# ScalarE seeds four of the closing sums in PSUM, and one conditioning tile is computed in another bank around the first low-rank products

## The chip, the cores and the metric

The kernel runs on one core of a Trainium2 chip. The time is device microseconds of one execution; the figure used for a kernel is the median of its runs. A profile is one further execution, recorded by the hardware profiler, whose time differs a little from the median.

## What is computed

The input has 1024 tokens of 512 numbers (32 sequences of 32 tokens). A conditioning layer makes `xt` out of `x`: a dense 512 x 512 product with a bias, and for each sequence a low-rank product with two matrices (rank 16) picked out of a table by the sequence's slot. A mixture of experts then runs on `xt`: a router gives each token two of 16 experts, each expert is a gated feed-forward layer (512 to 128 to 512), and a shared feed-forward layer (512 to 256 to 512) takes every token. The output is `x` plus all of that.

```python
base_out = jnp.einsum('bti,oi->bto', x, W) + b
lora_h = jnp.einsum('bti,bir->btr', x, A)             # A, Bm: of the sequence's slot
xt = base_out + jnp.einsum('btr,bro->bto', lora_h, Bm) * SCALING
...
y, _ = jax.lax.scan(step, jnp.zeros_like(xt), (ew1, eb1, ew2, eb2, ew3, eb3, gate.T))
z = jax.nn.silu(xt @ sw1 + sb1) * (xt @ sw2 + sb2) @ sw3 + sb3
return x + (y + z).reshape(shape)
```

## The kernel before, in words

The tokens are 8 tiles of 128 rows. There is no scheduler: each engine has its own program, written out by hand, which it works through strictly in order, and semaphores tie the engines together. PSUM is used as eight named banks of 128 x 512 float32.

**The conditioning stage** (from the start to about 46 us) makes the tiles of `xt`. A product of two float32 matrices is made as three products of rounded halves (`product`, high x high, high x low, low x high), so one tile takes 4 x 3 = 12 TensorE instructions of 512 columns, written `cond_w(i, first, last)` over chunks `first` to `last` of the four. The low-rank part goes in groups `g` of two tiles: TensorE turns the gathered rows (`turn_lora(g)`), ScalarE copies the turned block out (`loraA_sb`), TensorE multiplies (`lora_h(g)`), VectorE masks, ScalarE and VectorE split the result into halves (`lhT_h`, `lhT_l`), and `cond_lora(g)` adds six instructions onto the two tiles' banks. VectorE's `add_cond(i)` then adds the bias and writes the tile into `xt_ring`, and TensorE turns it (`turn_xt(i)`) for the router and for the shared layer.

The tokens `x` come in already transposed, in five chunks: chunk 0 is tile 0, chunk 1 tile 1, chunk 2 tiles 2 and 3, chunk 3 tiles 4 and 5, chunk 4 tiles 6 and 7. ScalarE rounds a chunk (`hi_xT`, tile `xT_h`), VectorE makes the rest (`lo_xT`, tile `xT_l`), and `cond_w(i, 0, ...)` waits for both (semaphore `xT_done`). The order of ScalarE's work in the first round (`i = 0`) is: `loraA_sb` of group 1 (it waits for `turn_lora(1)`), `loraB_h`, `xtT_whole` and `xtT_h` of tile 0, then `xT_h` of chunk 3.

`cond_bank(i)` says which bank a tile is summed in: three banks (0, 1, 7) in turn, so tile 3 shares bank 0 with tile 0, and `cond_w(3, 0, ...)` waits until VectorE has read tile 0.

**The middle** (46 to 130 us) is the shared layer's first half, the routing, and a loop over blocks of 128 routed tokens: gather, two products with the expert's weights, a third product, a scatter of the 128 result rows into the DRAM tensor `y_rows`.

**The closing stage** (from about 130 us). Of each token's two expert rows, the one from the lower expert is read back first (`low_sb`, semaphore `low_in`), the other in four loads of two tiles (`high_in`). For each tile TensorE makes the shared layer's second half in a bank (`shared_down`, six instructions, and `expert_bias`, one), and VectorE adds three things onto the tile's row block of `x`: the low rows times their gate (`add_low`), the high rows times theirs (`add_high`), and the bank (`add_shared`). For tiles 5 and 6 TensorE adds the low rows instead, as a product with a diagonal matrix of gates that ScalarE makes (`diag`, line 1358). The last tile is made in two halves of 256 columns. ScalarE's queue issues the output's stores as VectorE finishes the tiles (`acc_done`).

Of the kernel before, what the change touches and what calls it, by code (L numbers as in the profile page):

```python
# [10 lines left out]
ALU = mybir.AluOpType  # L11
ACT = mybir.ActivationFunctionType
AX = mybir.AxisListType

P = 128
SEQS, SEQ_LEN, DIM = 32, 32, 512
T = SEQS * SEQ_LEN
TILES = T // P
KC = DIM // P
# [15 lines left out]
HALF = T // 2  # L35
XCHUNKS = GROUPS_L + 1
WARM_UP = 10
LOW_ON_PE = (5, 6)
HALVES = (slice(0, DIM // 2), slice(DIM // 2, DIM))
STACK = 96  # L40
BIG = 3.0e38
# [19 lines left out]
def program(nc, x, xT, seq_slot, condWT, cond_b, lora, router_w, router_b, router_bias,  # L61
# [5 lines left out]
    with ExitStack() as ctx:  # L67
# [3 lines left out]
        def sem(name):  # L71
            return ctx.enter_context(nc.semaphore(name))

        bank = [ctx.enter_context(nc.psum_tensor(f"bank{i}", [P, 512], F32)) for i in range(8)]
# [25 lines left out]
        def at(kib, name, shape, dt=F32):  # L100
            return nc.alloc_sbuf_tensor_at(name, shape, dt, offset=arena_at + kib * 1024)
# [5 lines left out]
                    for g in range(GROUPS_L)]  # L107
        w12_sb = at(0, "w12_sb", [P, E * W12])
        low_sb = at(0, "low_sb", [P, UPPER_W12 + 2 * TILES * DIM])
        diag = at(104, "diag", [P, len(LOW_ON_PE), P])  # L110

        condW_split = at(64, "condW_h", [P, KC, DIM], F32R), at(72, "condW_l", [P, KC, DIM], F32R)
        xT_raw = at(80, "xT_raw01", [P, 2, 2, KC, P])
# [39 lines left out]
        ident = sb("ident", [P, P])  # L153
# [105 lines left out]
        y_done, y_copied = sem("y_done"), sem("y_copied")  # L259
        y_scattered = [sem(f"y_scattered{s}") for s in range(Y_RING)]  # L260
        shared_done = sem("shared_done")
        diag_ready = sem("diag_ready")
        low_in = sem("low_in")
        high_in = [sem(f"high_in{n}") for n in range(TILES // 2)]
        acc_done, out_stored = sem("acc_done"), sem("out_stored")
# [14 lines left out]
        def sums(i):  # L280
            return x_sb[:, i, :]

        def cond_bank(i):
            return bank[(0, 1, 7)[i % 3]]

        def hidden_bank(u, m):
            return bank[((7, 0), (2, 3), (1, 5), (7, 6))[u][m]]
# [7 lines left out]
        def shared_bank(i):  # L295
            return bank[(7, 0, 1, 2, 3, 4, 5, 6)[i]]

        def low_tiles(first, i, n=1):
            return low_sb[:, bass.ds(first + i * DIM, n * DIM)]

        def low_at(eng):
            return eng.value_load(eid[0:1, LOW_AT:LOW_AT + 1], min_val=0, max_val=UPPER_W12)
# [204 lines left out]
        def _(act):  # L507
# [179 lines left out]
            drained(act, left, drain)  # L687


            for n, i in enumerate(LOW_ON_PE):  # L690
                act.activation(diag[:, n, :], ident[:], ACT.Copy, scale=val[:, 0, i:i + 1]).then_inc(diag_ready, 1)

            for n in range(TILES - 1):
                act.wait_ge(acc_done, n + 1)
# [7 lines left out]
        def _(dve):  # L702
# [305 lines left out]
            def add(i, ins):  # L1008
                made[0] += 1
                added[i] = made[0]  # L1010
                ins.then_inc(dve_step, 1)

            def add_low(i):
                add(i, dve.scalar_tensor_tensor(out=sums(i), in0=low_tiles(first, i), scalar=val[:, 0, i:i + 1],
                                                in1=sums(i), op0=ALU.mult, op1=ALU.add))

            def add_high(i):
                dve.wait_ge(high_in[i // 2], 16)
                if i in added:
                    dve.wait_ge(dve_step, added[i])  # L1020
                add(i, dve.scalar_tensor_tensor(out=sums(i), in0=low_tiles(first, TILES + i), scalar=val[:, 1, i:i + 1],  # L1021
                                                in1=sums(i), op0=ALU.mult, op1=ALU.add))

            def add_shared(i, where=slice(0, DIM), half=0):
                dve.wait_ge(shared_done, i + 1 + half)
                dve.wait_ge(dve_step, added[i])
                dve.tensor_tensor(sums(i)[:, where], sums(i)[:, where], shared_bank(0 if half else i)[:, where], ALU.add).then_inc(acc_done, 1)

            dve.wait_ge(low_in, 16 * TILES // 2)
            add_low(0)  # L1030
            add_low(1)
            add_high(0)
            add_high(1)
            add_shared(0)
            add_low(2)
            add_shared(1)
            add_high(2)
            add_low(3)
            add_shared(2)
            add_high(3)  # L1040
            add_low(4)
            add_shared(3)
            add_high(4)
            add_low(7)
            add_shared(4)
            add_high(5)
            add_shared(5)
            add_high(7)
            add_high(6)
            add_shared(6)  # L1050
            for h, half in enumerate(HALVES):
                add_shared(TILES - 1, half, h)

# [2 lines left out]
        def _(pe):  # L1056
# [31 lines left out]
            def cond_w(i, first, last):  # L1088
                if i == 0 and first == KC // 2:
                    pe.wait_ge(xT_done, 1)  # L1090
                if first == 0:
                    pe.wait_ge(xT_done, i + 1 if i < 2 else i // 2 + 2)
                    if i >= 3:
                        pe.wait_ge(xt_ready, i - 2)
                for k in range(first, last):
                    if i == 0:
                        pe.wait_ge(condW_done, k + 1)
                    product(cond_bank(i)[:], xT_tile(k, i), [part[:, k, :] for part in condW_split],
                            start=(k == 0), stop=False)
# [20 lines left out]
            def cond_lora(g):  # L1120

                pe.wait_ge(lhT_done, g + 1)
                pe.wait_ge(loraB_done, g + 1)
                for n, (p, q) in enumerate(((0, 0), (0, 1), (1, 0))):
                    for i in range(2 * g, 2 * g + 2):
                        rows = slice(i % 2 * P // 2, (i % 2 + 1) * P // 2)
                        mm = pe.matmul(cond_bank(i)[:], lhT_split[p][rows, 0:P], loraB_split[q][rows, g % 2, :],  # L1127
                                       start=False, stop=(n == 2))
                        if n == 2:
                            mm.then_inc(cond_done, 1)  # L1130
# [8 lines left out]

            def logits_turned(q):  # L1140
                pe.wait_ge(xt_whole, 2 * q + 2)
                if q >= 1:
                    pe.wait_ge(shifted, q)
                for i in range(2):
                    for k in range(KC):
                        mm = pe.matmul(bank[6][k * COLS:(k + 1) * COLS, i * P:(i + 1) * P],  # L1146
                                       rw_split[:, k].rearrange("p m e -> p (m e)").bitcast(F32), xtT_whole[i][:, k, :],
                                       start=True, stop=True)
                mm.then_inc(lgT_done, 1)
# [40 lines left out]
            for i in range(TILES):  # L1190
                g = i // 2 + 1
                if i == 0:
                    cond_w(2, KC // 2, KC)
                if i % 2 == 0:
                    cond_lora(i // 2)
                if 0 < i < TILES - 2:
                    cond_w(i + 2, KC // 2, KC)
                if i == TILES - 2:
                    pe.wait_ge(sw12_done, 2)
                if i >= TILES - 2:  # L1200

                    shared_up(0, (0,), (i - TILES + 2) * KC // 2, (i - TILES + 3) * KC // 2)
                if i % 2 == 0 and i >= 2:
                    logits_turned((i - 2) // 2)
                if i % 2 == 0 and g < GROUPS_L:
                    turn_lora(g)
                if i % 2 == 1 and g < GROUPS_L:
                    lora_h(g)
                turn_xt(i)
                if i + 3 < TILES:  # L1210
                    cond_w(i + 3, 0, KC // 2)
                if i == 1:
                    pe.wait_ge(rw_done, 1)
                if i % 2 == 0 and i >= 2:
                    logits((i - 2) // 2)
# [122 lines left out]
            def sum_bank(i, cols):  # L1338
                return shared_bank(0 if cols == HALVES[1] else i)[:, cols]

            def shared_down(i, cols, fresh=True):
                for c in range(IC):
                    product(sum_bank(i, cols), [part[:, c, i * P:(i + 1) * P] for part in hsT_split],
                            [part[:, c, cols] for part in sw3_split], start=(fresh and c == 0), stop=False)

            def expert_bias(i, cols, last=True):
                return pe.matmul(sum_bank(i, cols), gateT[:, i * P:(i + 1) * P], b3s_split[:, cols], start=False, stop=last)

            for i in range(TILES - 1):
                if shared_bank(i) in (bank[5], bank[6]):  # L1350
                    pe.wait_ge(acc_done, 1)
                shared_down(i, slice(0, DIM))
                mm = expert_bias(i, slice(0, DIM), last=(i not in LOW_ON_PE))
                if i in LOW_ON_PE:
                    n = LOW_ON_PE.index(i)
                    pe.wait_ge(diag_ready, n + 1)
                    pe.wait_ge(low_in, 16 * TILES // 2)
                    mm = pe.matmul(shared_bank(i)[:], diag[:, n, :], low_tiles(first, i), start=False, stop=True)
                mm.then_inc(shared_done, 1)
            for cols in HALVES:  # L1360
                shared_down(TILES - 1, cols)
                expert_bias(TILES - 1, cols).then_inc(shared_done, 1)
# [49 lines left out]
```

## Time and profile before

| | us |
|---|---|
| median of 3 runs (149.95 to 150.14) | 150.02 |
| the profiled execution | 150.29 |
| its span, first to last instruction | 148.5 |
| TensorE (PE) busy | 140.6 |
| VectorE (DVE) busy | 90.7 |
| ScalarE (ACT) busy | 71.1 |
| GpSimd (POOL) busy | 51.5 |

The span is the stretch in which the profiler saw instructions of the program; some 1.8 us lie around it. A busy share is a mean over stages that have different limits, so each stage is read by itself. Times of rows count from the start of the span. The clock granted to TensorE is at its upper level throughout.

### The profile page before, as it was taken

The page shows a single profiled execution, that of the slowest core. Times are in us where ns is not written, and L with a number is a line of the kernel's source. Part 1 is how long each engine was busy: PE and PEld are TensorE (multiplying, and loading weights), DVE is VectorE, ACT ScalarE, POOL GpSimd, SP SyncE. Part 2 cuts the span into 40 slices and gives each one's busy share as a digit, 9 for nine tenths or more (in the row PEclk, how much of TensorE's full clock was granted, in tenths as well). Part 3 has the DMA queues.
Part 4 walks back from the last instruction along what each step waited for, and adds up shares of the span by engine and source line. Part 5 has one row for each costly group of instructions (what it writes and reads, how often), then busy time and mean ns, then how long its engine had stood idle before and what let it go on. Part 6 is the DMA issues. An engine that isn't in the chain of part 4 may idle for free.

```text
span 148.5 us, 3136 instructions
## 1 busy us (share of the span) xinstructions
PE 140.6 (95%) x995; PEld 110.9 (75%) x996; DVE 90.7 (61%) x236; ACT 71.1 (48%) x138; POOL 51.5 (35%) x67
## 2 busy tenths in 40 slices
PE   6995999999898999999999999999999999999991
PEld 7763677677575777888898887788878888778771
DVE  1665466327698978999872745564233422399992
ACT  3470355183754446037597665566655666300000
POOL 7543202000000002003752676767666566560000
PEclk9999999999999999999999999999999999999999
DMA  4977999999997699970664265877778999998774
GB/s 140 343 244 261 340 363 346 420 416 414 408 404 291 205 331 356 399 260 8 162 200 135 73 201 170 293 260 232 275 238 289 256 373 354 357 287 300 238 278 141
DMA packets 16911, 41.09 MB, mean 277 GB/s; under 512 B 2464, under 2 KB 2720, under 8 KB 16768
## 3 DMA queue, kind: packets, MB, share of 16 engines
q1 hardware_dynamic: 10336, 21.23, 40.5%
q0 software_dynamic: 3776, 12.59, 25.8%
q10 hardware_dynamic: 2784, 7.08, 12.4%
q8 instruction: 8, 0.13, 0.4%
q14 instruction: 7, 0.06, 0.1%
HBM read 31.98 MB, written 8.91 MB: 275 GB/s over the span
## 4 chain that ended last, share of the span: by engine, by line
PE 62%; DMA 15%; DVE 8%; issue 6%; ACT 3%; POOL 2%; POOLq 1%; SPq 0%; DVEq 0%
PE bank L1060 21%; PE bank L1269 19%; PE bank L1280 9%; DMA lora_raw<-in_lora,lora_row 6%; PE bank L1254 5%; DMA y_rows<-y_ring,slot_row 3%; DMA low_sb<-y_rows 3%; DMA slot_i<-in_seq_slot 2%; PE bank L1127 2%; PE bank L1137 2%; DVE xt_ring L760 1%; PE bank L1146 1%; POOL y_rows L477 1%; DVE x_sb L1021 1%; PE bank L1104 1%
## 5 line engine op out<-in xcount | busy, mean ns | idle before, releaser
L1269 PE MATMUL bank<-xgT_sb,w_now 128*128 128x128 f32 x288 | 35.2, 275 | 0.1
L1269 PEld LDWEIGHTS bank<-xgT_sb,w_now 128*128 128x128 f32 x288 | 33.6, 192 | 0.8 <-issue 0.8
L471 POOL DMA_INDIRECT xg_sb<-xt_rows,slot_tok x22 | 21.6, 983 | 20.5 <-DVE slot_tok L897 12.7
L477 POOL DMA_INDIRECT y_rows<-y_ring,slot_row x18 | 19.5, 1081 | 15.5 <-DVE y_ring L954 14.9
L946 DVE SCALAR_TENSOR_TENSOR hT_sb<-bank,b_now,glT_sb 128x128 f32<-128x128 f32 x18 | 6.3, 350 | 24.2 <-ACT glT_sb L639 22.6
L629 ACT COPY w_now<-w_sb 128x1024 f32 x18 | 18.9, 1048 | 1.8 <-DVEq L911 1.8
L621 ACT COPY xgT_sb<-bank 128x512 f32<-128x512 f32 x18 | 10.5, 585 | 17.9 <-PE bank L1254 17.0
L1280 PE MATMUL bank<-w_sb,hT_sb 128*128 x36 | 18.3, 593 | 0.0
L954 DVE COPY y_ring<-bank 128x512 f32<-128x512 f32 x18 | 12.4, 691 | 6.8 <-PE bank L1280 6.8
L1254 PEld LDWEIGHTS bank<-ident,xg_sb 128*128 128x128 f32 x72 | 8.9, 141 | 8.0 <-issue 7.9
L1060 PE MATMUL bank<-xtT_h,sw_h 128*128 128x512 f32 x32 | 13.2, 412 | 0.1
L1060 PE MATMUL bank<-condW_h,xT_h 128*128 128x512 f32 x29 | 12.5, 432 | 0.4 <-DVE condW_l L729 0.4
L1060 PE MATMUL bank<-xtT_h,sw_l 128*128 128x512 f32 x32 | 12.6, 393 | 0.0
L1060 PE MATMUL bank<-xtT_l,sw_h 128*128 128x512 f32 x32 | 12.5, 391 | 0.0
L458 POOL MEMSET gate<- 128x768 f32 x1 | 0.7, 740 | 32.0 <-PE bank L1157 32.0
L1060 PE MATMUL bank<-condW_h,xT_l 128*128 128x512 f32 x29 | 11.4, 392 | 0.0
L1060 PE MATMUL bank<-condW_l,xT_h 128*128 128x512 f32 x29 | 11.4, 391 | 0.0
L1254 PE MATMUL bank<-ident,xg_sb 128*128 128x128 f32 x72 | 10.8, 273 | 0.0
L438 POOL DMA_INDIRECT lora_raw<-in_lora,lora_row x4 | 4.1, 1037 | 10.9 <-DVE loraB_l L729 9.2
L729 DVE TENSOR_TENSOR xT_l<-xT_raw,xT_h 128x1024 fp32r<-128x1024 f32 (+2 forms) x6 | 5.2, 876 | 4.4 <-ACT xT_h L512 4.4
L1060 PE MATMUL bank<-sw_h,hsT_h 128*128 128x512 f32 (+1 forms) x18 | 7.5, 419 | 0.0
L639 ACT ACTIVATE glT_sb<-bank,b_now 128x128 f32<-128x128 f32 x18 | 6.7, 371 | 1.7 <-PE bank L1269 1.7
(188 smaller groups left out, 245.6 us busy)
## 6 DMA issues: line engine op xcount, KB each, us to landing
w_sb<-in_w SPq DMA_DIRECT2D x8, 1024.0 KB, 10.2
w_sb<-in_w ACTq DMA_DIRECT2D x2, 2048.0 KB, 14.5
low_sb<-y_rows SPq DMA_DIRECT2D x8, 512.0 KB, 6.5
xt_rows<-xt_ring SPq DMA_DIRECT2D x8, 256.0 KB, 5.8
x_sb<-in_x SPq DMA_DIRECT2D x8, 256.0 KB, 2.9
out<-x_sb ACTq DMA_DIRECT2D x7, 256.0 KB, 3.3
xT_raw<-in_xT SPq DMA_DIRECT2D x3, 512.0 KB, 6.8
sw_raw<-in_sw SPq DMA_DIRECT2D x1, 1024.0 KB, 5.4
```

The lines of the kernel that those rows point to most:

```text
L471: pool.indirect_dma_start(xg_sb[:, b % 4, :], None, xt_rows, bass.IndirectOffsetOnAxis(ap=slot_tok[:, b:b + 1], axis=0)).then_inc(gathered ...
L477: pool.indirect_dma_start(y_rows, bass.IndirectOffsetOnAxis(ap=slot_row[:, b:b + 1], axis=0), y_place(b), None).then_inc(y_scattered[b % Y ...
L621: act.copy(xgT_sb[:, s % 2], bank[s % 2][:].rearrange("p (k t) -> p k t", k=KC)).then_inc(xgT_copied, 1)
L629: act.copy(w12_now[:, s % 2, :], w12_sb[:, bass.ds(e * W12, W12)]).then_inc(w12_ready, 1)
L639: act.activation(glT_sb[:, s % 2, :], gate_bank(s)[:, 0:P], ACT.Silu, bias=b12_now[:, s % 2, 0:1]).then_inc(act_ready, 1)
L729: dve.tensor_tensor(lo, whole, hi.bitcast(F32), ALU.subtract).then_inc(made_sem, 1)
L946: dve.scalar_tensor_tensor(out=hT_sb[:, s % 2, :], in0=up_bank(s)[:, 0:P], scalar=b12_now[:, s % 2, 1:2], in1=glT_sb[:, s % 2, :], op0=ALU ...
L954: dve.tensor_copy(y_place(s), bank[5 + s % 2][:]).then_inc(y_copied, 1)
L1060: mm = pe.matmul(out, a[p], b[q], start=(start and n == 0), stop=(stop and n == 2))
L1254: mm = pe.transpose(bank[s % 2][:, k * P:(k + 1) * P], xg_sb[:, s % 4, k * P:(k + 1) * P], ident[:])
L1269: mm = pe.matmul(half[:, 0:P], w12_now[:, s % 2, (2 * k + m) * INTER:(2 * k + m + 1) * INTER], xgT_sb[:, s % 2, k, :], start=(k == 0), sto ...
L1280: pe.matmul(bank[5 + s % 2][:], hT_sb[:, s % 2, :], w3_sb[:, bass.ds(e * DIM, DIM)], start=True, stop=True).then_inc(y_done, 1)
```

## The change

Two edits, independent of each other.

The first is in the conditioning stage. Tile 3 gets bank 6, which nobody uses until the router's first product, so it needs not wait for VectorE. Its first six instructions, which stood behind `turn_xt(0)`, are moved ahead: three stand in front of `cond_lora(0)`, three between `cond_lora(0)` and `turn_lora(1)`. The router's first product waits until VectorE has read tile 3.

The second is in the closing stage. The two diagonal products are gone. For tiles 2 to 5, TensorE first issues `expert_bias` with the flag that starts a new sum (`open_sums`), four instructions in a row; ScalarE then overwrites each of those banks with the gated low rows (`low_placed`), and `shared_down` and a second `expert_bias` add onto them. VectorE keeps `add_low` for tiles 0, 1, 6 and 7 only. Its order is new too: for tile 6 the bank is added first, then come the high rows of 7, and the high rows of 6 are the last of them.

```diff
-LOW_ON_PE = (5, 6)
+LOW_PLACED = range(2, 6)
...
         def cond_bank(i):
-            return bank[(0, 1, 7)[i % 3]]
+            return bank[(0, 1, 7, 6, 1, 7, 0, 1)[i]]
...
-            for n, i in enumerate(LOW_ON_PE):
-                act.activation(diag[:, n, :], ident[:], ACT.Copy, scale=val[:, 0, i:i + 1]).then_inc(diag_ready, 1)
+            first = low_at(act)
+            act.wait_ge(low_in, 16 * TILES // 2)
+            for n, i in enumerate(LOW_PLACED):
+                act.wait_ge(sums_open, n + 1)
+                act.activation(shared_bank(i)[:], low_tiles(first, i), ACT.Copy, scale=val[:, 0, i:i + 1]
+                               ).then_inc(low_placed, 1)
...
+            for i in range(TILES):
+                if i not in LOW_PLACED:
+                    add_low(i)
             add_high(0)
             add_high(1)
...
+            for i in range(TILES - 2):
+                add_shared(i)
+                if i + 2 < TILES - 2:
+                    add_high(i + 2)
+            add_shared_first(TILES - 2)
+            add_high(TILES - 1)
+            add_high(TILES - 2, last=True)
             for h, half in enumerate(HALVES):
                 add_shared(TILES - 1, half, h)
...
-                    if i >= 3:
-                        pe.wait_ge(xt_ready, i - 2)
+                    if i >= TILES // 2:
+                        pe.wait_ge(xt_ready, (2, 3, 1, 5)[i - TILES // 2])
...
                 if i == 0:
                     cond_w(2, KC // 2, KC)
+                    cond_w(3, 0, 1)
                 if i % 2 == 0:
                     cond_lora(i // 2)
+                if i == 0:
+                    cond_w(3, 1, KC // 2)
...
                 turn_xt(i)
-                if i + 3 < TILES:
+                if 0 < i and i + 3 < TILES:
                     cond_w(i + 3, 0, KC // 2)
...
+            for i in LOW_PLACED:
+                open_sums(i)
             for i in range(TILES - 1):
                 if shared_bank(i) in (bank[5], bank[6]):
                     pe.wait_ge(acc_done, 1)
-                shared_down(i, slice(0, DIM))
-                mm = expert_bias(i, slice(0, DIM), last=(i not in LOW_ON_PE))
-                if i in LOW_ON_PE:
-                    n = LOW_ON_PE.index(i)
-                    pe.wait_ge(diag_ready, n + 1)
-                    pe.wait_ge(low_in, 16 * TILES // 2)
-                    mm = pe.matmul(shared_bank(i)[:], diag[:, n, :], low_tiles(first, i), start=False, stop=True)
-                mm.then_inc(shared_done, 1)
+                if i in LOW_PLACED:
+                    pe.wait_ge(low_placed, LOW_PLACED.index(i) + 1)
+                shared_down(i, slice(0, DIM), fresh=(i not in LOW_PLACED))
+                expert_bias(i, slice(0, DIM)).then_inc(shared_done, 1)
```

On TensorE, around the first low-rank products, the program before has the last product of tile 2, `cond_lora(0)` (the rows with `loraB`), `turn_lora(1)` (`ident,lora_raw`), `turn_xt(0)` (`ident,xt_ring`), and then tile 3 (`condW`), of which twelve rows follow in one piece:

```order
L1060 MATMUL bank<-condW_h,xT_l_57 128x512
L1127 MATMUL bank<-loraB_h,lhT_h 128x512 x2
L1127 MATMUL bank<-loraB_l,lhT_h 128x512 x2
L1127 MATMUL bank<-loraB_h,lhT_l 128x512 x2
L1104 MATMUL bank<-ident,lora_raw 128x128 x4
L1137 MATMUL bank<-ident,xt_ring_88 128x128 x4
L1060 MATMUL bank<-condW_h,xT_h_56 128x512
L1060 MATMUL bank<-condW_l,xT_h_56 128x512
L1060 MATMUL bank<-condW_h,xT_l_57 128x512
```

At the same place in the change, the first three rows are tile 3's first three products:

```order
L1063 MATMUL bank<-condW_h,xT_h_56 128x512
L1063 MATMUL bank<-condW_l,xT_h_56 128x512
L1063 MATMUL bank<-condW_h,xT_l_57 128x512
L1130 MATMUL bank<-loraB_h,lhT_h 128x512 x2
L1130 MATMUL bank<-loraB_l,lhT_h 128x512 x2
L1130 MATMUL bank<-loraB_h,lhT_l 128x512 x2
L1063 MATMUL bank<-condW_h,xT_h_56 128x512
L1063 MATMUL bank<-condW_l,xT_h_56 128x512
L1063 MATMUL bank<-condW_h,xT_l_57 128x512
L1107 MATMUL bank<-ident,lora_raw 128x128 x4
L1140 MATMUL bank<-ident,xt_ring_87 128x128 x4
```

Six products of tile 3 have moved from behind `turn_xt(0)` to in front of `turn_lora(1)`; six more of it still follow `turn_xt(0)`, and behind those come `lora_h(1)`, `turn_xt(1)` and tile 4, as before.

On VectorE, at the very end of the program before, the rows with `low_sb` are gated additions (the ISA rows set an address) and those with `bank` add a bank; the first row here is tile 5's high rows:

```order
L1021 SCALAR_TENSOR_TENSOR x_sb<-low_sb,val,x_sb 128x512
L1027 TENSOR_TENSOR x_sb<-x_sb,bank 128x512
L1021 ISA
L1021 SCALAR_TENSOR_TENSOR x_sb<-low_sb,val,x_sb 128x512
L1021 ISA
L1021 SCALAR_TENSOR_TENSOR x_sb<-low_sb,val,x_sb 128x512
L1027 TENSOR_TENSOR x_sb<-x_sb,bank 128x512
L1027 TENSOR_TENSOR x_sb<-x_sb,bank 128x256 x2
```

At the end of the change, the first row is tile 5's high rows too:

```order
L1024 SCALAR_TENSOR_TENSOR x_sb<-low_sb,val,x_sb 128x512
L1034 TENSOR_TENSOR x_sb<-x_sb,bank 128x512 x2
L1039 TENSOR_TENSOR x_sb<-x_sb,bank 128x512
L1024 ISA
L1024 SCALAR_TENSOR_TENSOR x_sb<-low_sb,val,x_sb 128x512
L1024 ISA
L1024 SCALAR_TENSOR_TENSOR x_sb<-low_sb,val,x_sb 128x512
L1034 TENSOR_TENSOR x_sb<-x_sb,bank 128x256 x2
```

Tile 6's bank (line 1039) now stands ahead of the last two gated additions, which were ahead of it; only the two halves of tile 7 follow them.

## Rows read from the trace of the kernel before

**Rows 1.** The page: busy time, share of the span, instructions, by engine.

```profile
PE 140.6 (95%) x995; PEld 110.9 (75%) x996; DVE 90.7 (61%) x236; ACT 71.1 (48%) x138; POOL 51.5 (35%) x67
```

**Rows 2.** Timeline, PE, 17 to 31 us: start, us, engine, line, operation, out<-in [idle before].

```profile
19.04 0.40 PE L1127 MATMUL bank<-loraB_h,lhT_l 64*128 64x512 f32 x2
19.36 0.66 PE L1104 MATMUL bank<-ident,lora_raw 128*128 128x128 f32 x4
20.21 0.66 PE L1137 MATMUL bank<-ident,xt_ring 128*128 128x128 f32 x4 [0.19 <-DVE xt_ring L760]
20.63 0.47 PE L1060 MATMUL bank<-condW_h,xT_h 128*128 128x512 f32 x1
...
24.57 0.50 PE L1060 MATMUL bank<-condW_h,xT_h 128*128 128x512 f32 x1
...
26.15 0.50 PE L1127 MATMUL bank<-loraB_h,lhT_h 64*128 64x512 f32 x2
...
26.72 0.40 PE L1127 MATMUL bank<-loraB_h,lhT_l 64*128 64x512 f32 x2
27.04 0.50 PE L1060 MATMUL bank<-condW_h,xT_h 128*128 128x512 f32 x1
27.38 0.40 PE L1060 MATMUL bank<-condW_l,xT_h 128*128 128x512 f32 x1
```

**Rows 3.** Timeline, ACT, 15 to 30 us.

```profile
20.06 0.59 ACT L522 COPY loraA_sb<-bank 128x512 f32<-128x512 f32 x1 [2.35 <-PE bank L1104]
...
22.21 1.04 ACT L512 CAST xT_h<-xT_raw 128x1024 fp32r<-128x1024 f32 x1
```

**Rows 4.** Timeline, DVE, 16 to 30 us.

```profile
23.29 1.22 DVE L729 TENSOR_TENSOR xT_l<-xT_raw,xT_h 128x1024 fp32r<-128x1024 f32 x1 [1.40 <-ACT xT_h L512]
...
25.08 0.29 DVE L729 TENSOR_TENSOR lhT_l<-lhT_sb,lhT_h 128x128 fp32r<-128x128 f32 x1 [0.36 <-ACT lhT_h L531]
...
27.15 1.29 DVE L760 TENSOR_TENSOR xt_ring<-bank,condb_sb 128x512 f32<-128x512 f32 x2 [1.18 <-PE bank L1127]
```

**Rows 5.** The chain that ended last, in order of time: start, us, what.

```profile
29.27 0.60 PE bank L1104 x4
...
45.92 0.96 PE bank L1127 x5
```

**Rows 6.** Timeline, PE, 31 to 44 us: its one wait there.

```profile
40.38 0.66 PE L1137 MATMUL bank<-ident,xt_ring 128*128 128x128 f32 x4 [0.65 <-DVE xt_ring L760]
```

**Rows 7.** Timeline, PE, the closing stage.

```profile
130.81 0.39 PE L1060 MATMUL bank<-sw_l,hsT_h 128*128 128x512 f32 x1
...
140.06 0.39 PE L1347 MATMUL bank<-b3s_split,gateT 96*128 96x512 f32 x1
...
142.53 0.40 PE L1347 MATMUL bank<-b3s_split,gateT 96*128 96x512 f32 x1
...
145.18 0.28 PE L1347 MATMUL bank<-b3s_split,gateT 96*128 96x256 f32 x1
```

**Rows 8.** Timeline, DVE, the closing stage.

```profile
131.33 1.41 DVE L1014 SCALAR_TENSOR_TENSOR x_sb<-low_sb,val,x_sb 128x512 f32<-128x512 f32 x2
...
140.34 0.74 DVE L1014 SCALAR_TENSOR_TENSOR x_sb<-low_sb,val,x_sb 128x512 f32<-128x512 f32 x1
141.00 0.68 DVE L1027 TENSOR_TENSOR x_sb<-x_sb,bank 128x512 f32<-128x512 f32 x1
141.60 0.74 DVE L1021 SCALAR_TENSOR_TENSOR x_sb<-low_sb,val,x_sb 128x512 f32<-128x512 f32 x1
...
144.57 1.35 DVE L1027 TENSOR_TENSOR x_sb<-x_sb,bank 128x512 f32<-128x512 f32 x3
```

**Rows 9.** The chain that ended last: the last load of high rows.

```profile
137.62 4.96 DMA low_sb<-y_rows
```

**Rows 10.** By stretch: PE busy (x), PEld, DVE, ACT, POOL, granted clock, DMA share, GB/s.

```profile
12.50:14.30 1.80, 0.10 (x1) 0.00 (x0) 0.54 (x4) 0.00 (x0) 0.00 (x0) 1.00 0.68 256
130.00:146.00 16.00, 15.46 (x69) 11.71 (x67) 15.66 (x25) 0.00 (x0) 2.33 (x2) 1.00 0.77 255
```

More of the change, by code:

```diff
@@ L109, in program @@
         low_sb = at(0, "low_sb", [P, UPPER_W12 + 2 * TILES * DIM])
-        diag = at(104, "diag", [P, len(LOW_ON_PE), P])
         condW_split = at(64, "condW_h", [P, KC, DIM], F32R), at(72, "condW_l", [P, KC, DIM], F32R)
@@ L261, in program @@
         shared_done = sem("shared_done")
-        diag_ready = sem("diag_ready")
+        sums_open, low_placed = sem("sums_open"), sem("low_placed")
         low_in = sem("low_in")
@@ L1015, in add_low, with add_high @@
                                                 in1=sums(i), op0=ALU.mult, op1=ALU.add))
-            def add_high(i):
+            def add_high(i, last=False):
                 dve.wait_ge(high_in[i // 2], 16)
@@ L1020, in add_high @@
                     dve.wait_ge(dve_step, added[i])
-                add(i, dve.scalar_tensor_tensor(out=sums(i), in0=low_tiles(first, TILES + i), scalar=val[:, 1, i:i + 1],
-                                                in1=sums(i), op0=ALU.mult, op1=ALU.add))
+                ins = dve.scalar_tensor_tensor(out=sums(i), in0=low_tiles(first, TILES + i), scalar=val[:, 1, i:i + 1],
+                                               in1=sums(i), op0=ALU.mult, op1=ALU.add)
+                if last:
+                    ins.then_inc(acc_done, 1)
+                else:
+                    add(i, ins)
             def add_shared(i, where=slice(0, DIM), half=0):
@@ L1027, in add_shared, with add_shared_first @@
                 dve.tensor_tensor(sums(i)[:, where], sums(i)[:, where], shared_bank(0 if half else i)[:, where], ALU.add).then_inc(acc_done, 1)
+            def add_shared_first(i):
+                dve.wait_ge(shared_done, i + 1)
+                dve.wait_ge(dve_step, added[i])
+                add(i, dve.tensor_tensor(sums(i), sums(i), shared_bank(i)[:], ALU.add))
             dve.wait_ge(low_in, 16 * TILES // 2)
-            add_low(0)
-            add_low(1)
+            for i in range(TILES):
+                if i not in LOW_PLACED:
+                    add_low(i)
             add_high(0)
             add_high(1)
[L1034 to L1050, printed above, removed]
+            for i in range(TILES - 2):
[5 more added lines that the diff above has]
+            add_high(TILES - 2, last=True)
             for h, half in enumerate(HALVES):
@@ L1141, in logits_turned @@
                 pe.wait_ge(xt_whole, 2 * q + 2)
+                if q == 0:
+                    pe.wait_ge(xt_ready, TILES // 2)
                 if q >= 1:
@@ L1344, in shared_down, with expert_bias, open_sums @@
                             [part[:, c, cols] for part in sw3_split], start=(fresh and c == 0), stop=False)
-            def expert_bias(i, cols, last=True):
-                return pe.matmul(sum_bank(i, cols), gateT[:, i * P:(i + 1) * P], b3s_split[:, cols], start=False, stop=last)
+            def expert_bias(i, cols, start=False, stop=True):
+                return pe.matmul(sum_bank(i, cols), gateT[:, i * P:(i + 1) * P], b3s_split[:, cols], start=start, stop=stop)
+            def open_sums(i):
+                expert_bias(i, slice(0, DIM), start=True, stop=False).then_inc(sums_open, 1)
+            for i in LOW_PLACED:
+                open_sums(i)
             for i in range(TILES - 1):
```

## The prediction

> **What bounds the kernel now.** I read the page first: TensorE is busy for 140.6 of 148.5 us [rows 1], so a change pays only where it removes a TensorE wait or TensorE work that nothing else replaces, and it costs wherever it makes TensorE wait. Then the timelines of the two places that the change touches, engine by engine, and the chain that ended last, to see what carries a delay on.
>
> In the conditioning stage TensorE looks gapless, but it is so by a hair. Its work between `turn_lora(1)` at 19.36 and tile 4's first product at 24.57 lasts 5.21 us [rows 2]. Beside it runs a second chain, released by that same `turn_lora(1)`: ScalarE waits 2.35 us for it, starts `loraA_sb` at 20.06 and then runs five instructions without a pause, of which the last, `xT_h` of chunk 3 (tiles 4 and 5), ends at 22.21 + 1.04 = 23.25 [rows 3]. VectorE waits 1.40 us for that and makes `xT_l`, until 23.29 + 1.22 = 24.51 [rows 4]. Tile 4's first product needs both halves of chunk 3, and starts at 24.57. The two chains meet within 0.06 us.
>
> In the closing stage TensorE and VectorE are both full: of 16 us VectorE is busy for 15.66 and TensorE for 15.46 [rows 10]. TensorE's last instruction starts at 145.18 and ends at 145.46 [rows 7]; VectorE's last three additions run from 144.57 to 145.92 [rows 8].
>
> **First edit: tile 3 around the low-rank products.** What it means to remove is the pause between `turn_lora(1)` and `turn_xt(0)`. Four turns follow each other by about 0.42 (20.21 to 20.63 for `turn_xt(0)`), so `turn_lora(1)` is issued by 19.78 and TensorE idles 0.43 until 20.21 [rows 2].
>
> New times on TensorE. Products follow each other by 0.231 (40 of them between 130.81 and 140.06 [rows 7]). A change of kind costs more: from the last low-rank pair to a product 26.72 to 27.04 = 0.32, to the product after that 0.34 [rows 2]. Three products of tile 3 ahead of `cond_lora(0)` add 3 x 0.231 = 0.69. Between its last pair and `turn_lora(1)`, where 0.32 passed (19.04 to 19.36), there now pass 0.32 + 0.34 + 0.23 + 0.32 = 1.21 (the last step taken like the other changes of kind), 0.89 more. So `turn_lora(1)` moves by 0.69 + 0.89 = 1.58, to 20.94.
>
> TensorE's own work behind it shrinks. `turn_xt(0)` follows at 21.36 without a pause, since VectorE, which starts at the end of `cond_lora(0)`, has tile 0 ready 0.69 later than before and `turn_xt(0)` comes 1.15 later. Then only six products of tile 3 are left instead of twelve, so that TensorE would reach tile 4 at 24.57 - 0.43 (the pause) + about 0.24 (one more change of kind) = 24.38. If that were all, the edit would bring 0.19.
>
> But the second chain starts from `turn_lora(1)`. ScalarE's five instructions go from 20.06 to 21.64 and end at 23.25 + 1.58 = 24.83; it was idle before them, and none of them is dropped or reordered. VectorE's `xT_l` ends at 26.09, and tile 4's first product starts at about 26.15 instead of 24.57. TensorE now waits there for some 1.77 us (24.38 to 26.15), where the trace of before shows no wait. Behind tile 4's six products stands `cond_lora(1)`, 26.15 before and 27.73 now; its input `lhT_l`, ready at 25.37 [rows 4], is at 26.95 and waits no longer than that. **The first edit costs 1.58 us**, because tile 3's six products were the cover of the second chain, and they are spent ahead of the instruction that starts it.
>
> Whether 1.58 stays: VectorE's reading of tiles 2 and 3 hangs on `cond_lora(1)` (it waited 1.18 for it [rows 4]), the router's first product and `turn_lora(2)` follow on TensorE, and from `turn_lora(2)` the chain that ended last goes through ScalarE and VectorE to `cond_lora(3)` at 45.92 [rows 5]. TensorE's later wait, 0.65 at 40.38, is for VectorE's tile, which hangs on that same chain [rows 6]; so there is no slack that swallows the delay. Behind 46 us TensorE is gapless, and loop, scatters and loads follow it. The router's new wait for tile 3's read costs nothing by the rows: both reads end at 27.15 + 1.29 = 28.44 [rows 4], the router's product stands behind six products at about 27.04 + 0.34 + 4 x 0.231 + 0.32 = 28.62, and both move alike. Bounds: at least 0.84 (if only `lhT_l`, 26.95 + 0.04 against 26.15, held TensorE), at most 1.7 (0.1 for my changes of kind).
>
> **Second edit: seeds in PSUM.** TensorE loses two diagonal products. Between the biases of tiles 5 and 6 lie 142.53 - 140.06 = 2.47 [rows 7] where seven products take 7 x 0.231 = 1.62, so one costs 0.85, and two about 1.7. It gains four `expert_bias` to open sums, 4 x 0.231 = 0.93. Net TensorE is 0.77 to 0.8 shorter: tile 6's bias stands at 140.06 + 1.62 + 0.93 = 142.61 and ends at 143.00, tile 7's second half ends at 145.46 - 0.79 = 144.67.
>
> ScalarE gains four writes of 128 x 512 into PSUM, which no row shows. The nearest rows are 0.59 (512 numbers out of PSUM) and 1.04 (1024 numbers) [rows 3]; nothing at all would be the lower bound. I take 0.59. ScalarE has ended its loop work by then. The four begin when the low rows are in, which they were by 131.33 when VectorE started on them [rows 8]; so they end by 133.7, and by 135.5 at the upper bound. TensorE needs the first of them at tile 2, 130.81 + 17 x 0.231 = 134.74, and one more every 1.62. The cover is 2.8 us for the first at 0.59, and 2.3 at 1.04: nothing. What is queued behind them on ScalarE are the output's stores, and the first tile is ready only at about 135.9.
>
> VectorE loses two gated additions. What follows a gated addition comes 0.66 behind its start (140.34 to 141.00), what follows a bank's 0.60 (141.00 to 141.60) [rows 8]. From 131.33: four low rows and two high rows, then the bank of tile 0 at 135.3 and of tile 5 at about 141.4, where it has caught up with TensorE. The next in its order is tile 6's bank, for which TensorE makes it wait until 143.03. 0.60 behind it come tile 7's high rows, at 143.63; its load landed at 137.62 + 4.96 = 142.58 [rows 9], so there is a cover of 1.0. Then tile 6's high rows at 144.29 and the two halves from 144.95; halves and bank together took 1.35 at the end before, of which the bank has 0.60, so the halves take 0.75, and the end is at 145.70 against 145.92. So most of what both engines lose goes into VectorE's wait for tile 6: **the second edit brings 0.2 us**. The stores behind are the same two halves and a tile before them, ready 0.2 earlier. Bounds: a gain of 0.79, if TensorE's whole saving reached the end, and a loss of 0.2, if VectorE's three full instructions took their whole durations one after the other and the halves 0.15 more (0.68 + 2 x 0.74 + 0.75 + 0.15 = 3.06 from 143.03).
>
> **Sum.** 150.29 + 1.58 - 0.20 = 151.67 in the profiled execution's terms. That execution is 0.27 above the median, so 150.02 + 1.38 = 151.40.
>
> **Rivals.** (A) The edit does what it looks made for: the bank removes the pause, TensorE comes to tile 4 at 24.38 and finds chunk 3 ready. Time 150.02 - 0.19 - 0.20 = 149.6. For it speaks that the trace records no wait at 24.57. It decides if ScalarE's run of five ends 1.7 us earlier than I put it; against it stands that this run starts at the end of `turn_lora(1)` in rows 3 and has no pause to give. (B) Chunk 3 is ready in time, but `cond_lora(1)` waits for `lhT_l`: 150.02 + 0.84 - 0.20 = 150.7. (C) A part of the delay is taken back before 46 us. At most it is the 0.65 of rows 6 and a wait of like size at `cond_lora(3)`, about 1.15 in all: 150.02 + 1.58 - 1.15 - 0.20 = 150.25, which is within 0.2% of 150.02, the bound within which a measurement of this kernel can't tell it from no change. Against it: both waits are for work that is itself late. (D) The closing stage brings 0.79: 150.8.
>
> (E) The new wait lowers TensorE's clock, and the products behind it, 24.57 to 28.7, run at the lower level: some 4 us more, about 155. Rows 10 speak against it: from 12.5 to 14.3 TensorE was as good as idle (0.10 of 1.80 us) for as long as it will be here, and the granted clock stayed at 1.00, which is 2.4 GHz. The Trainium skill (TensorE: Matmul & The Clock Gate, "HAM oscillation") warns that waits between bursts of products can bring the halved clock back; by that rule it would be (E), and this trace does not bear it out for a wait of this length.
>
> **How the numbers follow.** Forecast 0.72, with (D) 0.04 beside it, (B) 0.08, (C) 0.06, (A) 0.08, (E) 0.02. The predicted time is 151.4. The range leaves out (A), (C) and (E), 0.16, and takes in (B), (D) and the bounds: from 150.5 to 151.9. Slower by over 0.2%: 0.72 + 0.04 + 0.08 + 0.02 = 0.86; within: 0.06; faster: 0.08.
>
> **What would show it.** `turn_lora(1)` at about 20.9 and ScalarE's `xT_h` of chunk 3 at about 23.8. A TensorE wait of about 1.8 us before tile 4's first product, released by VectorE's `xT_l`. No pause ahead of `turn_xt(0)`. The block from 46 us on later by 1.6 with unchanged inner times. In the closing stage, four short ScalarE rows done 2 us before TensorE needs them, and a VectorE wait of over a microsecond for tile 6's bank. I am wrong if tile 4 starts before 25 us, or if the stretch from 28 to 46 us becomes shorter.

## The result and the profile after

The change runs in 151.47 us (median of 10 runs, 150.82 to 152.11) where the kernel before, measured beside it, takes 150.05 (10 runs, 149.51 to 150.81). The ratio is 1.009 with a 95% interval of 1.0065 to 1.0116, so the change costs 1.35 us (0.98 to 1.74). The forecast was 1.38. Executions that took over 1.5% longer than the fastest of their kernel are left out of every ratio here, and one trace, that of the run e6_chunk3_only, is of such an execution.

The profiled execution of the change took 150.85 us, only 0.56 more than that of before. First see why it looks so cheap. This is the timeline of TensorE (PE) in the change from 13 to 26 us; the first row is `turn_lora(0)`, and `[...]` is the idle time before the row and what ended it.

```profile
13.75 0.63 PE L1107 MATMUL bank<-ident,lora_raw 128*128 128x128 f32 x4 [0.64 <-DMA lora_raw<-in_lora,lora_row]
...
19.11 0.40 PE L1130 MATMUL bank<-loraB_h,lhT_l 64*128 64x512 f32 x2
19.43 0.50 PE L1063 MATMUL bank<-condW_h,xT_h 128*128 128x512 f32 x1
...
20.00 0.39 PE L1063 MATMUL bank<-condW_h,xT_l 128*128 128x512 f32 x1
20.24 0.60 PE L1107 MATMUL bank<-ident,lora_raw 128*128 128x128 f32 x4
20.67 0.60 PE L1140 MATMUL bank<-ident,xt_ring 128*128 128x128 f32 x4
...
23.16 0.66 PE L1140 MATMUL bank<-ident,xt_ring 128*128 128x128 f32 x4
25.38 0.50 PE L1063 MATMUL bank<-condW_h,xT_h 128*128 128x512 f32 x1 [1.56 <-DVE xT_l L732]
```

`turn_lora(0)` waits for the first gather of low-rank rows. That gather happened to land earlier in this execution: the row stands at 13.75, in the trace of before at 14.34. The change touches nothing before this row, so everything behind it is read as a distance from it. These are two rows of before, `turn_lora(0)` and `turn_xt(1)`:

```profile
14.34 0.63 PE L1104 MATMUL bank<-ident,lora_raw 128*128 128x128 f32 x4 [1.74 <-DMA lora_raw<-in_lora,lora_row]
...
24.13 0.66 PE L1137 MATMUL bank<-ident,xt_ring 128*128 128x128 f32 x4
```

`turn_lora(1)` comes 20.24 - 13.75 = 6.49 behind it, before 19.36 - 14.34 = 5.02 [rows 2]: 1.47 later. Tile 4's first product comes 11.63 behind it, before 24.57 - 14.34 = 10.23: **1.40 later**. The pause ahead of `turn_xt(0)` is gone, and a wait of 1.56 for `xT_l` has come up ahead of tile 4. (The 1.56 is counted from the modelled end of `turn_xt(1)`, 23.16 + 0.66. Before, tile 4 followed `turn_xt(1)`, at 24.13 in that trace, by 0.44, so the new pause is 25.38 - 23.16 - 0.44 = 1.78.)

The same stretch on ScalarE (ACT) and VectorE (DVE), which answers to [rows 3, 4]:

```profile
20.87 0.59 ACT L521 COPY loraA_sb<-bank 128x512 f32<-128x512 f32 x1 [3.77 <-PE bank L1107]
...
23.02 1.04 ACT L511 CAST xT_h<-xT_raw 128x1024 fp32r<-128x1024 f32 x1
```

```profile
24.10 1.22 DVE L732 TENSOR_TENSOR xT_l<-xT_raw,xT_h 128x1024 fp32r<-128x1024 f32 x1 [1.40 <-ACT xT_h L511]
...
25.89 0.29 DVE L732 TENSOR_TENSOR lhT_l<-lhT_sb,lhT_h 128x128 fp32r<-128x128 f32 x1 [0.36 <-ACT lhT_h L530]
...
27.96 1.29 DVE L763 TENSOR_TENSOR xt_ring<-bank,condb_sb 128x512 f32<-128x512 f32 x2 [1.18 <-PE bank L1130]
```

ScalarE now sits idle for 3.77 us, not 2.35, until `turn_lora(1)` releases `loraA_sb`; then its run of five takes as long as before (20.87 to 24.06, before 20.06 to 23.25). VectorE's `xT_l` ends at 25.32, and tile 4 starts 0.06 behind it. The waits of TensorE, in sum, count and longest, have one new entry at the top, and the chain that ended last now goes through it:

```profile
PE bank L1063 <- DVE xT_l L732: 1.6, 1, 1.6
...
PE bank L1140 <- DVE xt_ring L763: 0.7, 1, 0.7
```

```profile
20.87 0.59 ACT loraA_sb L521
...
23.02 1.05 ACT xT_h L511
24.10 1.23 DVE xT_l L732
25.38 1.66 PE bank L1063 x6
...
46.72 0.96 PE bank L1130 x5
```

From tile 4 to `cond_lora(3)` it is 46.72 - 25.38 = 21.34 us, before 45.92 - 24.57 = 21.35 [rows 2, 5]: nothing of the delay is taken back. The second wait above, 0.7 for a tile, is that of [rows 6], as long as it was. By stretch (columns as in [rows 10]; the granted clock is the third number from the end):

```profile
22.50:25.50 3.00, 1.44 (x38) 1.04 (x38) 1.60 (x3) 1.56 (x2) 0.94 (x1) 1.00 1.02 401
...
130.00:147.00 17.00, 15.47 (x71) 12.08 (x69) 14.59 (x24) 2.53 (x4) 2.33 (x2) 1.00 0.72 249
```

TensorE stands still for half of the first stretch, and the clock stays at 1.00, which is 2.4 GHz. In the closing stage VectorE is no longer full (14.59 of 17), and ScalarE has its four seeds (2.53). That stage in the change, on TensorE, ScalarE and VectorE:

```profile
131.35 1.16 PE L1355 MATMUL bank<-b3s_split,gateT 96*128 96x512 f32 x4
...
135.56 0.40 PE L1063 MATMUL bank<-sw_h,hsT_h 128*128 128x512 f32 x1
...
143.40 0.40 PE L1355 MATMUL bank<-b3s_split,gateT 96*128 96x512 f32 x1
...
145.19 0.28 PE L1355 MATMUL bank<-b3s_split,gateT 96*128 96x256 f32 x1
```

```profile
132.01 2.53 ACT L693 ACTIVATE bank<-low_sb,val 128x512 f32 x4 [2.68 <-PE bank L1355]
```

```profile
142.22 0.69 DVE L1034 TENSOR_TENSOR x_sb<-x_sb,bank 128x512 f32<-128x512 f32 x1 [0.23 <-PE bank L1355]
143.83 0.69 DVE L1039 TENSOR_TENSOR x_sb<-x_sb,bank 128x512 f32<-128x512 f32 x1 [0.92 <-PE bank L1355]
144.44 1.41 DVE L1024 SCALAR_TENSOR_TENSOR x_sb<-low_sb,val,x_sb 128x512 f32<-128x512 f32 x2
145.76 0.74 DVE L1034 TENSOR_TENSOR x_sb<-x_sb,bank 128x256 f32<-128x256 f32 x2
```

The stage starts at 131.35, before at 130.50, with the product ahead of the first one in [rows 7]:

```profile
130.50 0.47 PE L1060 MATMUL bank<-sw_h,hsT_h 128*128 128x512 f32 x1
```

Its last TensorE row comes 13.84 behind the start, before 14.68: TensorE got 0.84 shorter. Its end on VectorE, 145.76 + 0.74 = 146.50, comes 15.15 behind the start, before 145.92 - 130.50 = 15.42: only 0.27 shorter, since VectorE waits 0.92 us for tile 6's bank.

So the two profiled executions are accounted for: the closing stage starts 0.85 later (1.44 measured from `turn_lora(0)`, less the 0.59 by which the gather landed earlier), and it is 0.27 shorter, which makes +0.58; they differ by 0.56.

### The profile page after: what moved, and what is told of

Same layout as the page of the kernel before. It is cut to its first block, busy times and chain, and to the rows that moved or that the text cites. A ratio compares the mean times of both kernels' runs of the same rounds, so it can differ in the third digit from the quotient of the medians.

```text
span 149.1 us, 3136 instructions
## 1 busy us (share of the span) xinstructions
PE 139.9 (94%) x995; PEld 110.9 (74%) x996; DVE 89.5 (60%) x234; ACT 73.1 (49%) x140; POOL 51.6 (35%) x67
## 4 chain that ended last, share of the span: by engine, by line
PE 73%; DMA 8%; DVE 7%; ACT 5%; issue 4%; DVEq 1%; SPq 0%
PE bank L1063 27%; PE bank L1277 22%; PE bank L1288 10%; DMA lora_raw<-in_lora,lora_row 5%; PE bank L1262 5%; DMA slot_i<-in_seq_slot 2%; PE bank L1130 2%; PE bank L1355 2%; DVE xT_l L732 2%; ACT xT_h L511 1%; PE bank L1151 1%; PE bank L1107 1%; ACT xtT_whole L538 1%; DVE xt_ring L763 1%; DVE sw_l L732 1%
## 5 line engine op out<-in xcount | busy, mean ns | idle before, releaser
L1063 PEld LDWEIGHTS bank<-condW_h,xT_h 128*128 128x128 f32 x29 | 5.5, 188 | 4.5 <-DVE xT_l L732 1.8
```

Source lines behind the costliest of these rows:

```text
L1063: mm = pe.matmul(out, a[p], b[q], start=(start and n == 0), stop=(stop and n == 2))
```

## The experiments

The four of the first set ran on one chip, where the kernel before took 149.93 (31 runs), the other two on another, where it took 150.06 (23 runs). Every kernel computes the whole function. Price in us is the ratio less one, times the time of before; the medians in the third column can differ by more or less than that (e1_front's by 1.98 us).

| run | what it has | us | ratio (95%) | price |
|---|---|---|---|---|
| e1_front | first edit alone | 151.91 | 1.010 (1.0061 to 1.0139) | +1.5 |
| e2_close | second edit alone | 149.65 | 0.9987 (0.9965 to 1.0009) | -0.2 |
| e3_half | first edit, three products moved of six | 150.78 | 1.0042 (1.0006 to 1.0077) | +0.6 |
| e4_chunk3 | whole change, chunk 3 made early | 149.38 | 0.9956 (0.9936 to 0.9977) | -0.7 |
| e5_high7 | e4 with tile 7's high rows earlier | 149.54 | 0.9971 (0.9946 to 0.9996) | -0.4 |
| e6_chunk3_only | kernel before, chunk 3 made early | 150.11 | 0.9999 (0.9974 to 1.0025) | 0.0 |

**Each edit by itself.** The first two kernels are the kernel before with one half of the diff. The first edit alone:

```diff
-            return bank[(0, 1, 7)[i % 3]]
+            return bank[(0, 1, 7, 6, 1, 7, 0, 1)[i]]
...
                     cond_w(2, KC // 2, KC)
+                    cond_w(3, 0, 1)
...
                     cond_lora(i // 2)
+                if i == 0:
+                    cond_w(3, 1, KC // 2)
...
-                if i + 3 < TILES:
+                if 0 < i and i + 3 < TILES:
                     cond_w(i + 3, 0, KC // 2)
```

> The first edit alone (tile 3 in bank 6, six of its products ahead of turn_lora(1)), with the closing stage of before. Theory (second chain: turn_lora(1), five ScalarE instructions, VectorE's xT_l, tile 4's first product): turn_lora(1) about 1.5 us later against the first turn_lora(0), and tile 4's first product as much later, with a TensorE wait of 1.5 to 1.8 us for xT_l; the time is 1.4 to 1.6 us above before, about 151.5. Rival A (the pause ahead of turn_xt(0) is what counted, and the loss of the change sits in the closing stage): no wait, 0.2 us below before, about 149.85.

It costs 1.5 us, with a wide interval (0.9 to 2.1). The timeline of TensorE in this kernel, rows as above:

```profile
14.42 0.63 PE L1104 MATMUL bank<-ident,lora_raw 128*128 128x128 f32 x4 [1.45 <-DMA lora_raw<-in_lora,lora_row]
...
20.95 0.60 PE L1104 MATMUL bank<-ident,lora_raw 128*128 128x128 f32 x4
...
26.09 0.50 PE L1060 MATMUL bank<-condW_h,xT_h 128*128 128x512 f32 x1 [1.54 <-DVE xT_l L729]
```

Tile 4 comes 11.67 behind `turn_lora(0)`, 1.44 later than before, with the same wait for `xT_l`. So the loss is the first edit's, and the rival by which it gains (A) falls.

The second edit alone:

```diff
-LOW_ON_PE = (5, 6)
+LOW_PLACED = range(2, 6)
...
+            for i in LOW_PLACED:
+                open_sums(i)
...
```

> The second edit alone (seeds in PSUM, VectorE's new order), with the conditioning stage of before. Theory: TensorE's closing work 0.8 us shorter, but VectorE waits about 1 us for tile 6's bank, so that the time is 0.2 to 0.3 us below before, about 149.8, hardly to be told from no change. Rival A: the closing stage is what costs, about 151.5. Rival D (TensorE's whole saving reaches the end): 149.25.

Its middle is the -0.2 expected, and the interval (-0.5 to +0.1) does not tell it from no change. The traces do tell it. The closing stage, from its first product to VectorE's end, lasts 15.37 to 15.42 us in the four kernels that have the old one (before, e1, e3, e6), and 15.15 to 15.17 in the change, in this kernel (129.99 to 145.14) and in e4. So the second edit saves 0.20 to 0.27 there.

**Half the dose.** Tile 3 in its own bank, with three products moved ahead of `cond_lora(0)` and three left behind `turn_xt(0)`:

```diff
                     cond_w(2, KC // 2, KC)
+                    cond_w(3, 0, 1)
...
                 turn_xt(i)
-                if i + 3 < TILES:
+                if i == 0:
+                    cond_w(3, 1, KC // 2)
+                elif i + 3 < TILES:
                     cond_w(i + 3, 0, KC // 2)
```

> Half a dose of the first edit, with the closing stage of before: three products of tile 3 in bank 6 stand ahead of cond_lora(0), and the next three stay behind turn_xt(0) as before. Theory: turn_lora(1) is later by three products, 0.69 us, the second chain with it, and tile 4's first product too; 0.7 us above before, about 150.75, half of what e1_front costs. Rival (the loss is one of bank 6 or of the router's new wait, and not of how far turn_lora(1) is pushed back): as much as e1_front, or nothing.

TensorE in this kernel, `turn_lora(0)`, `turn_lora(1)` and tile 4:

```profile
13.96 0.63 PE L1104 MATMUL bank<-ident,lora_raw 128*128 128x128 f32 x4 [1.83 <-DMA lora_raw<-in_lora,lora_row]
...
19.68 0.66 PE L1104 MATMUL bank<-ident,lora_raw 128*128 128x128 f32 x4
...
24.88 0.50 PE L1060 MATMUL bank<-condW_h,xT_h 128*128 128x512 f32 x1 [0.45 <-DVE xT_l L729]
```

Tile 4 comes 10.92 behind `turn_lora(0)`: +0.69, against +1.40 with six products moved. `turn_lora(1)` is 0.70 later (5.72 against 5.02), so tile 4 moves by as much as `turn_lora(1)` does, and the wait that is recorded is the smaller for it. The time, +0.6 (0.1 to 1.2), is in keeping, with a wide interval.

**Taking the second chain off `turn_lora(1)`.** If the cost comes only from `xT_h` and `xT_l` of chunk 3 standing behind `loraA_sb` on ScalarE, it must go when they are made before that. The whole change, with chunk 3 moved on both engines:

```diff
             hi_lora(0)
             hi_lhT(0)
+            hi_xT(3)
...
-                if i % 2 == 0 and g + 2 < XCHUNKS:
+                if i == 2:
                     hi_xT(g + 2)
...
                     add_cond(i + 1)
+                if i == 0:
+                    lo_xT(3)
...
-                if i % 2 == 0 and g + 2 < XCHUNKS:
+                if i == 2:
                     lo_xT(g + 2)
```

> The whole change, with chunk 3's halves made earlier: ScalarE's xT_h of chunk 3 stands ahead of loraA_sb of group 1, in the 3.8 us for which ScalarE waits for turn_lora(1), and VectorE's xT_l behind the two additions of tiles 0 and 1, where it waited 1.2 us. No work is added. Theory: no TensorE wait ahead of tile 4, cond_lora(1) 1.6 to 1.8 us earlier than in the change, and all of the first edit's cost gone: 149.7, that is 1.75 below the change and 0.2 to 0.4 below before. Rival C or another reason for the loss (the second low-rank group, lhT_l, or the chain from 28 to 46 us is the bound anyway): half of that or less, 150.6 to 151.5.

The timelines of TensorE, ScalarE and VectorE in this kernel:

```profile
14.64 0.63 PE L1110 MATMUL bank<-ident,lora_raw 128*128 128x128 f32 x4 [2.06 <-DMA lora_raw<-in_lora,lora_row]
...
21.14 0.60 PE L1110 MATMUL bank<-ident,lora_raw 128*128 128x128 f32 x4
...
24.08 0.65 PE L1143 MATMUL bank<-ident,xt_ring 128*128 128x128 f32 x4
24.49 0.47 PE L1066 MATMUL bank<-condW_h,xT_h 128*128 128x512 f32 x1
```

```profile
17.91 1.04 ACT L511 CAST xT_h<-xT_raw 128x1024 fp32r<-128x1024 f32 x1
21.78 0.59 ACT L521 COPY loraA_sb<-bank 128x512 f32<-128x512 f32 x1 [2.83 <-PE bank L1110]
```

```profile
21.65 1.22 DVE L733 TENSOR_TENSOR xT_l<-xT_raw,xT_h 128x1024 fp32r<-128x1024 f32 x1
```

`turn_lora(1)` is as late as in the change (6.50 behind `turn_lora(0)`), but `xT_h` fills ScalarE's idle time ahead of it, `xT_l` ends at 22.87, and tile 4 follows `turn_xt(1)` by 0.41 without a wait. It comes 9.85 behind `turn_lora(0)`: 0.38 earlier than before, 1.78 earlier than in the change. `cond_lora(3)` is at 45.83, 31.19 behind `turn_lora(0)`, before 31.58: the 0.39 is kept so far. The kernel beats the one before by 0.66 us (0.34 to 0.96). By the rows, its closing stage starts (at 130.49) 0.31 earlier than before, measured from `turn_lora(0)`, and lasts 15.17, which is 0.25 less: 0.56 in all. With it the place and the whole size of the cost are shown, since one order on two engines takes it away.

The reverse control is the kernel before with chunk 3 early and neither edit.

> Before, with chunk 3's halves made earlier as in e4_chunk3, and neither edit of the change. Theory: xT_l of chunk 3 is ready 2 us sooner, but TensorE itself comes to tile 4 within 0.06 us of where it came before, so the time is that of before, 149.9 to 150.0; the chain costs only where TensorE's cover has been spent. Rival (chunk 3 was late already before, and the gain of e4_chunk3 is from that alone): as far below before as e4_chunk3 less the closing stage's part, about 149.5.

No change (-0.4 to +0.4): before, TensorE reached tile 4 just as chunk 3 was ready, so an earlier chunk 3 alone has nothing to give. Its trace says the same: tile 4 comes 5.18 behind `turn_lora(1)` (21.43 to 26.61), before 5.21. What e4 gains comes from the two edits, once the new order hides their cost. (A stretch of this trace ahead of `turn_lora(1)` is read in the last section.)

**VectorE's wait for tile 6.** e4 with tile 7's high rows ahead of tile 6's bank, to see whether VectorE's wait (0.55 in e4, 0.92 in the change) can be filled:

```diff
-            add_shared_first(TILES - 2)
             add_high(TILES - 1)
+            add_shared_first(TILES - 2)
             add_high(TILES - 2, last=True)
```

> e4_chunk3, with VectorE's addition of tile 7's high rows ahead of tile 6's bank instead of behind it, to use the wait of 0.55 to 0.93 us that the traces of the change, of the second edit alone and of e4_chunk3 show there. Theory (the closing saving went into that wait): up to 0.6 us below e4_chunk3, 148.8 to 149.3, as far as the last load of high rows lands 0.6 us ahead of tile 6's bank. Rival (that load is as late as the bank: it landed at 143.2 in e4_chunk3's profile, where tile 6's bank was read from 142.98): no gain or a loss of up to 0.3, 149.3 to 149.7.

The end of VectorE's program in e4, and then in this kernel:

```profile
142.98 0.69 DVE L1042 TENSOR_TENSOR x_sb<-x_sb,bank 128x512 f32<-128x512 f32 x1 [0.55 <-PE bank L1358]
143.59 1.41 DVE L1027 SCALAR_TENSOR_TENSOR x_sb<-low_sb,val,x_sb 128x512 f32<-128x512 f32 x2
144.91 0.75 DVE L1037 TENSOR_TENSOR x_sb<-x_sb,bank 128x256 f32<-128x256 f32 x2
```

```profile
142.18 0.75 DVE L1027 SCALAR_TENSOR_TENSOR x_sb<-low_sb,val,x_sb 128x512 f32<-128x512 f32 x1 [0.52 <-DMA low_sb<-y_rows]
142.85 0.68 DVE L1042 TENSOR_TENSOR x_sb<-x_sb,bank 128x512 f32<-128x512 f32 x1
143.74 0.75 DVE L1027 SCALAR_TENSOR_TENSOR x_sb<-low_sb,val,x_sb 128x512 f32<-128x512 f32 x1 [0.21 <-DVE x_sb L1042]
```

No gain over e4 shows in the time (0.9971 against 0.9956, on two chips, intervals overlapping); in the traces the stage is 0.12 shorter (15.05 against 15.17). In e4 the chain that ended last runs through the last load, which lands at 143.22, 0.37 ahead of its use. The wait for the bank is gone, but 0.52 for the last load stands in its place. Tile 6's high rows must then follow its own bank at once, which costs a pause of 0.21: they start 0.89 behind it, where the high rows of another tile start 0.61 behind (142.98 to 143.59).

## Why the prediction was right, and where it was off

- **`turn_lora(1)` moves to 20.94, by 1.58.** It moved by 1.47. Two terms of that step were too large. I took the last step, from a product to transposes, as 0.32 like the other changes of kind; it is 0.24 (20.00 to 20.24). The three products ahead of `cond_lora(0)` shifted it by 0.66 (its last pair comes 5.36 behind `turn_lora(0)`, before 4.70), not 0.69.
- **The second chain moves by the same 1.58.** `loraA_sb` started 0.63 behind `turn_lora(1)`, not 0.70, because those transposes took 0.60, not 0.66. So the chain moved by 1.40, and tile 4 and `lhT_l` with it (25.89 is 12.14 behind `turn_lora(0)`, before 10.74). Its five instructions kept their length, and the mechanism stands as written: e3 shows it by dose, e4 by taking it away.
- **TensorE alone would reach tile 4 0.19 earlier.** This was too little: e4 shows 0.38. I charged one more change of kind, 0.24, against the pause of 0.43; the row of e4 gives back all but 0.05 of that pause. The term stood in rival (A) and in the size of the wait, not in the forecast.
- **The wait of 1.77.** 1.78 as a pause, 1.56 as the trace records it. That it agrees is chance: the chain came 0.18 less late than forecast, and TensorE 0.19 earlier.
- **No one takes it back.** Held: 21.34 against 21.35 to `cond_lora(3)`, and the closing stage's start is 1.44 later. The wait of 0.65 stayed as it was, which excludes (C). `cond_lora(1)` had no wait for `lhT_l` of its own, which excludes (B).
- **TensorE 0.77 to 0.8 shorter at the end.** 0.84.
- **Four seeds at 0.59, covered by 2.8 us.** They take 0.68 each and start 0.62 apart; the first is ready at 132.69 and needed at 135.56, 2.87 later. TensorE did not wait for them.
- **The end 0.20 earlier.** 0.27. The steps of VectorE's last five rows were each within 0.05 of the forecast, measured from the stage's start: tile 6's bank 12.48 against 143.03 - 130.50 = 12.53, the end 15.15 against 15.20; tile 7's load landed 1.1 ahead of its use (137.62 issued, 5.7 to landing, 144.44), where I had 1.0. That these two agree is chance: from the stage's start the load was issued 0.85 earlier than before, and it took 0.7 longer. The wait for tile 6's bank was to be over a microsecond: from start to start it is 143.83 - 142.22 - 0.60 = 1.01, and the trace records 0.92 of it, from the end of the row before. (D) is excluded: the saving of 0.84 did not reach the end.
- **The clock (E).** It stayed at 1.00 across the new wait. The Trainium skill (TensorE: Matmul & The Clock Gate, "HAM oscillation") describes waits that are longer than this pause of 1.78 us, so the prediction's "by that rule it would be (E)" read it too broadly. The last section has a longer wait.

By the rows the sum is thus 1.40 - 0.27 = 1.13, a quarter of a microsecond under the forecast of 1.38, and both terms missed to that side. The medians differ by 1.42 and the ratio says 1.35, nearer to the forecast than to the rows; that closeness is in part luck. The 0.2 to 0.3 between rows and medians is within the interval of the ratio (0.98 to 1.74); one profile of each kernel can't say what it consists of, if anything.

## What to carry to other kernels

Work that fills one engine while another catches up had its place here: behind the instruction that starts the other engine's chain. Moved ahead of it, it removed a small pause (0.43) and delayed the whole chain by about its own length; so before moving a block past an instruction, look up who waits for that instruction, and when their last result is needed. And where the waiting engine has idle time ahead of the late start, look for work in its queue that does not depend on it: moving chunk 3 into ScalarE's 3.77 us of idleness turned a loss of 1.35 us into a gain of 0.66.

## What the runs showed of the hardware

**After one long wait TensorE's clock stood lower.** In the profiled execution of e6 the first gather landed late. By stretch and on the timeline of TensorE:

```profile
14.00:15.00 1.00, 0.12 (x1) 0.15 (x2) 0.00 (x0) 0.00 (x0) 0.00 (x0) 0.89 0.17 66
15.00:16.00 1.00, 1.00 (x5) 1.00 (x6) 0.00 (x0) 0.00 (x0) 0.00 (x0) 0.50 0.13 43
...
18.00:19.00 1.00, 1.00 (x35) 0.55 (x33) 0.00 (x0) 0.00 (x0) 0.32 (x1) 0.90 0.94 385
19.00:20.00 1.00, 1.00 (x8) 0.82 (x6) 0.48 (x2) 0.52 (x2) 0.64 (x1) 1.00 0.98 401
```

```profile
14.88 1.09 PE L1107 MATMUL bank<-ident,lora_raw 128*128 128x128 f32 x4 [2.85 <-DMA lora_raw<-in_lora,lora_row]
...
17.05 0.63 PE L1063 MATMUL bank<-condW_h,xT_h 128*128 128x512 f32 x1
17.48 0.63 PE L1063 MATMUL bank<-condW_l,xT_h 128*128 128x512 f32 x1
```

After a wait of 2.85 us the granted clock stood at 0.50, which is 1.2 GHz, until a little after 18 us, and products followed each other by 0.43 instead of 0.231. Tile 4 came 11.73 behind `turn_lora(0)` instead of 10.23, so the drop cost 1.5 us. The same wait was 2.06 us in e4 and 1.83 in e3, and there the clock stayed up. The Trainium skill (TensorE: Matmul & The Clock Gate, "HAM oscillation") states that a wait between bursts of products, when it is long enough, brings back the halved clock. This trace agrees with that, though the wait is shorter than those of the section's example. It is one execution, and no run varied the wait alone, so that the wait is the cause is not shown. A drop as in rival (E) can thus occur in this kernel, though the new pause did not bring it, and this one cost 1.5 us where I had put 4.

**The first gather decides where a trace begins.** `turn_lora(0)` stood between 13.74 (e2) and 14.88 (e6) in the traces of these kernels, none of which changes anything ahead of it. That is 1.1 us, nearly the whole effect under study, and most of it goes on through the kernel: in e2, 0.60 earlier than before at this row, the closing stage starts 0.51 earlier.

**ScalarE into PSUM.** The four seeds of 128 x 512 took 0.68 us each; ScalarE's copy of as many numbers out of PSUM took 0.59 (`loraA_sb`), and its cast of as many from SBUF to SBUF 0.62 (`loraB_h`). The Trainium skill (ScalarE: Activation LUTs, "Step-by-step: what each stage is for") calls PSUM the faster destination for ScalarE. These rows do not show that, but they are not the same operation either: the seed reads a gate for each partition, the copy and the cast do not.
